# Rows of B and C one chunk ahead, softplus first on ScalarE, and two LayerNorms from one statistic, in a two-layer kernel with a state-space scan

**Profiler page.** The page is one execution under the profiler, slowest core; times in us unless marked ns, Lnnn a source line. Parts: engine busy times, 40 slices in busy tenths (PEclk is TensorE's granted clock), DMA queues, the critical chain, the costliest instruction groups (busy, mean ns, idle before and its releaser), DMA issues.

```text
span 5357.9 us, 67772 instructions
## 1 busy us (share of the span) xinstructions
PE 3859.4 (72%) x23040; PEld 2533.9 (47%) x23040; DVE 3446.6 (64%) x6145; ACT 2102.8 (39%) x3731; POOL 625.7 (12%) x484
## 2 busy tenths in 40 slices
PE   3577768686677777768676777767777777686766
PEld 2444536354363544536445364543635445364533
DVE  2357576665757657576575756657576575766757
ACT  1243344433345343344433444333353433444343
POOL 0001102011020100102011020100201011020111
PEclk7688888887888878888887887877888888888878
DMA  3111111011111111110111110111110111101100
GB/s 84 28 29 28 29 29 25 9 28 32 27 30 17 16 30 28 30 29 12 22 28 32 27 30 3 28 32 27 30 22 12 30 28 30 29 16 16 28 3 3
DMA packets 82081, 135.90 MB, mean 25 GB/s; under 512 B 14202, under 2 KB 75794, under 8 KB 76946
## 3 DMA queue, kind: packets, MB, share of 16 engines
q1 hardware_dynamic: 81684, 130.87, 15.4%
HBM read 87.83 MB, written 42.99 MB: 24 GB/s over the span
## 4 chain that ended last, share of the span: by engine, by line
PE 36%; issue 36%; DVE 15%; ACT 7%; POOL 3%; DMA 2%; SPq 1%; DVEq 0%; ACTq 0%; POOLq 0%
PE ps_bb L749 5%; DVE sb_hst L1099 4%; PE ps_am L568 4%; PE ps_sc L518 3%; PE ps_bc L725 2%; PE ps_sc L516 2%; PE ps_bc L726 2%; PE ps_bc L727 2%; PE ps_sc L543 2%; ACT sb_tmp L1382 2%; PE ps_am L570 1%; POOL sb_parts L1620 1%; PE ps_sc L541 1%; PE ps_bc L695 1%; ACT sb_brow L1473 1%
## 5 line engine op out<-in xcount | busy, mean ns | idle before, releaser
L703 PE MATMUL ps_bc<-sb_hst,sb_ident 128*128 128x512 f32 x1024 | 618.2, 735 | 257.8 <-DVE sb_hst L1108 256.9
L940 DVE TENSOR_REDUCE sb_mx<-ps_sc 128x4 f32<-128x1024 f32 (+1 forms) x384 | 463.2, 1222 | 479.3 <-PE ps_sc L518 474.9
L516 PE MATMUL ps_sc<-sb_mask_qk,sb_identb 128*128 128x128 bf16 x2048 | 451.4, 274 | 400.1 <-DMA sb_ks<-part_scratch 298.9
L1099 DVE TENSOR_TENSOR_SCAN sb_hst<-sb_da,sb_dbu 128x1024 f32<-128x1024 f32 x256 | 598.9, 2339 | 0.0
L1382 ACT ACTIVATE sb_tmp<-ps_sc 128x768 f32<-128x768 f32 x512 | 410.7, 810 | 363.4 <-PE ps_sc L549 358.2
L516 PEld LDWEIGHTS ps_sc<-sb_mask_qk,sb_identb 128*128 128x128 bf16 x2048 | 257.2, 127 | 483.5 <-DMA sb_ks<-part_scratch 233.7
L1630 POOL TENSOR_TENSOR sb_nb_acc<-sb_nb_acc,sb_brow 128x512 f32<-128x512 f32 x256 | 335.4, 1310 | 1202.6 <-ACT sb_brow L1517 1202.6
L518 PE MATMUL ps_sc<-sb_ks,sb_qs 72*128 72x256 bf16 (+1 forms) x2048 | 473.0, 319 | 0.0
L703 PEld LDWEIGHTS ps_bc<-sb_hst,sb_ident 128*128 128x128 f32 x1024 | 212.2, 224 | 493.8 <-DVE sb_hst L1108 329.8
L1125 DVE TENSOR_TENSOR sb_dbu<-sb_brow,sb_u 128x1024 f32<-128x1024 f32 x256 | 314.2, 1232 | 202.2 <-ACT sb_brow L1473 200.4
L679 PE MATMUL ps_bb<-sb_bcp,sb_pick 96*128 96x512 bf16 x512 | 228.6, 447 | 232.8 <-ACT sb_x_yn L1473 135.0
(11 more groups left out here) (206 smaller groups left out, 7708.5 us busy)
## 6 DMA issues: line engine op xcount, KB each, us to landing
part_scratch<-sb_parts SPq DMA_DIRECT2D x288, 128.0 KB, 2.4
sb_qs<-part_scratch SPq DMA_DIRECT2D x128, 256.0 KB
sb_ks<-part_scratch SPq DMA_DIRECT2D x128, 256.0 KB
sb_xin<-in_x SPq DMA_DIRECT2D x16, 256.0 KB, 2.9
sb_qs<-part_scratch SPq DMA_DIRECT2D x32, 128.0 KB
sb_ks<-part_scratch SPq DMA_DIRECT2D x32, 128.0 KB
out_y<-sb_nb_acc SPq DMA_DIRECT2D x16, 256.0 KB, 2.4
sb_da<-in_w SPq DMA_DIRECT2D x1, 1024.0 KB
```

What stands on the lines that cost most here:

```text
L516: mm(dst[:, (j + 1) * n - P:(j + 1) * n], identb[:, :], mask_qk[:, :], start=True, stop=False, skip_group_check=True)
L703: last = mm(bc.buf("y")[:, d * T:(d + 1) * T], ident[:, :], hsr.buf(use)[:, j * T:(j + 1) * T], start=False, stop=(g == NCH - 1 and j == 1))
L940: V.tensor_reduce(mx[:, 2 * s + qt, h0:h0 + 2 * T // n], sc.buf(use).rearrange("p (h k) -> p h k", k=n), AX.X, ALU.max, negate=True).then_ ...
L1099: V.tensor_tensor_scan(hsr.buf(use), dar.buf(use), dbr.buf(use), 0.0, ALU.mult, ALU.add)\
```

**Starting point.**

- time, median of 3: 5369.25 us
- the profiled execution: time, span: 5359.75 us, 5357.9 us
- PE busy: 3859.4 us (72%)
- DVE busy: 3446.6 us (64%)
- ACT busy: 2102.8 us (39%)
- POOL busy: 625.7 us (12%)
- granted TensorE clock, mean: 0.823
- chain that ended last: PE 36%, issue 36%, DVE 15%, ACT 7%, POOL 3%, DMA 2%

**Computes.**

```python
x = x + attention_rope(ln(x))               # 16 heads of 8, causal, q/k/v/o with biases
h = ln(x)                                   # the second block: its own norm, attention, experts
h = h + attention(layernorm(h) * ln1_w)     # norm of a norm
h = h + moe(layernorm(h) * ln2_w)           # 8 experts, 2 chosen, gelu
x = x + h
h = ln(x)                                   # the third block: a state-space layer
xn = layer_norm(h) * ln_g + ln_b            # norm of a norm
u, z = split(xn @ W_in.T);  u = silu(conv4(u) + conv_b)
dt_in, B, C = split(u @ W_x.T)              # 8, 16 and 16 wide
dt = softplus(dt_in @ W_dt.T + dt_bias)     # 256 channels
for t in range(256):                        # 16 states of each channel
    s = exp(dt[t] * A) * s + dt[t] * B[t] * u[t]
    y[t] = sum(s * C[t])
x = x + (h + ((y + u * D) * silu(z)) @ W_out.T)
x = x + moe_glu(ln(x))                      # 16 experts, 4 chosen, clipped glu
```

**Patch.** Three parts. (1) The spread and the copy of each row of B and C are placed one chunk earlier (`ROWS_FIRST`, `ROWS_AT`), the matmuls that start the sum (`start_y`) come before the first rows, and within the scan the sum of a chunk stays at the chunk's end. (2) In softplus, ScalarE takes Abs and Exp straight from PSUM ahead of the row copies, followed by Ln; the clamped value max(x + bias, 0) is made by VectorE; the rows and the decays follow. (3) Where two norms stand in a row, the second's statistic is worked out from the first's variance v: the second's variance is v / (v + eps), both roots come from one GpSimd instruction, and both results are made from the same input. `NEXT_AT` goes from 10 to 8, and VectorE's `second_part(0, 1)` moves behind the first product with B.

```diff
 SCORES_AT = [[6, 7], [8, 9], [10, 11], [12, 13], [14, 15]] + [[]] * (2 * NCH - 5)
-OUT_AT, NEXT_AT = 5, 10
+OUT_AT, NEXT_AT = 5, 8
 ATTEND_AT = [[2], [3], [4], [5, 6], [7], [8], [9], [10], [11], [12], [13], [14], [15]] + [[]] * (E1 - 13)
 OUT1_AT = 13
-ROWS = 4
+ROWS_FIRST = [(0, k) for k in range(4)] + [(1, 0), (1, 1)]
+ROWS_AT = [[(g + 1 + d, k) for k in ((0, 1) if d else (2, 3)) if g + 1 + d < NCH] for g in range(NCH) for d in range(ND)]
...
                 for g in (2, 3):
                     front(max_pass, 0, 1, g)
                 back(project_dt)
-                for g in (4, 5):
-                    front(max_pass, 0, 1, g)
+                front(max_pass, 0, 1, 4)
+                front(max_pass, 0, 1, 5)
+                back(start_y)
                 back(spread_row, 0, 0)
                 back(spread_row, 0, 1)
                 front(max_turn, 0, 1)
                 back(spread_row, 0, 2)
-                front(attend, 0, 0, 0)
                 back(spread_row, 0, 3)
-                back(start_y)
-                for g in range(1, 6):
+                for g in range(6):
                     front(attend, 0, 0, g)
+                    if 1 <= g <= 2:
+                        back(spread_row, 1, g - 1)
 
                 for c, (g, d) in enumerate(chunks):
-                    if g + 1 < NCH:
-                        back(spread_row, g + 1, 2 * d)
+                    for row in ROWS_AT[c][:1]:
+                        back(spread_row, *row)
                     for n in SCORES_AT[c]:
                         front(attend, 0, n // (H // 2), n % (H // 2))
-                    if g + 1 < NCH:
-                        back(spread_row, g + 1, 2 * d + 1)
+                    for row in ROWS_AT[c][1:]:
+                        back(spread_row, *row)
...
+
+            def statistics_twice(it, steps, src, stats, mv, ve, var):
+
+                for t in range(NT):
+                    last = V.bn_stats(stats[:, t, :], src[:, t, :])
+                steps.note(last)
+                dve.wait_ge(*steps.now(it))
+                V.memset(ve[:, :, :], 0.0)
+                for t in range(NT):
+                    last = V.bn_aggr(mv[:, t, :], stats[:, t, :])
+                steps.note(last)
+                dve.wait_ge(*steps.now(it))
+                steps.note(V.tensor_scalar(ve[:, 0, :], mv[:, :, 1], EPS, None, ALU.add))
+                dve.wait_ge(*steps.now(it))
+                steps.note(V.reciprocal(ve[:, 1, :], ve[:, 0, :]))
+                dve.wait_ge(*steps.now(it))
+                steps.note(V.tensor_tensor(ve[:, 1, :], ve[:, 1, :], mv[:, :, 1], ALU.mult))
+                dve.wait_ge(*steps.now(it))
+                V.tensor_scalar(ve[:, 1, :], ve[:, 1, :], EPS, None, ALU.add).then_inc(var.sem, 1)
+
+            def apply_twice(it, k, steps, src, once, twice, mv, rstd, rstd_s, norm):
+
+                dve.wait_ge(*rstd_s.at(it, k + 1))
+                steps.note(V.tensor_tensor(rstd[:, 1, :], rstd[:, 1, :], rstd[:, 0, :], ALU.mult))
+                dve.wait_ge(*steps.now(it))
+                for n, dst in ((1, twice), (0, once)):
+                    for t in range(NT):
+                        last = V.tensor_scalar(dst[:, t, :], src[:, t, :], mv[:, t, 0:1], rstd[:, n, t:t + 1],
+                                               ALU.subtract, ALU.mult)
+                    last.then_inc(norm.sem, 1)
...
+            def softplus_x(it):
+
+                dve.wait_ge(*bc.filled(it, "dt"))
+                for d in range(ND):
+                    dve.wait_ge(*spa_ready.at(it, d + 1))
+                    last = V.tensor_scalar(sp_x[:, d * T:(d + 1) * T], bc.buf("dt")[:, d * T:(d + 1) * T],
+                                           dt_bias[:, d:d + 1], 0.0, ALU.add, ALU.max)
+                last.then_inc(bc.sem_free("dt"), 1)
...
                 dve.wait_ge(*dve_b.now(it))
-                dve_b.note(V.scalar_tensor_tensor(out=sp_x, in0=sp_x, scalar=0.0, in1=sp_e,
-                                                  op0=ALU.max, op1=ALU.subtract))
+                dve.wait_ge(*bc.released(it, "dt"))
+                dve_b.note(V.tensor_tensor(sp_x, sp_x, sp_e, ALU.subtract))
...
-                back(stats_b, 0, x2)
+                back(statistics_twice, dve_b, x2, st_b, mv_b, ve_b, var_b)
                 front(maximum, 0, 0, 2)
-                back(apply_b, 0, x2, xl)
-                if b is not None:
-                    dve.wait_ge(*norm_b.at(b, 1))
-                back(stats_b, 1, xl)
+                back(apply_twice, 0, dve_b, x2, xl, nb, mv_b, rstd_b, rstd_s_b, norm_b)
                 front(maximum, 0, 0, 3)
-                back(apply_b, 1, xl, nb)
...
+                back(softplus_x)
                 front(maximum, 0, 1, 4)
                 front(maximum, 0, 1, 5)
                 back(softplus_w)
-                front(second_part, 0, 1)
                 back(softplus)
                 back(dt_u)
-
                 back(dt_b_u, 0)
+                front(second_part, 0, 1)
+
                 for c in range(len(chunks)):
...
                         front(residual, x1, ("proj", 0), x1)
-                        front(stats_a, 1, x1)
+                        front(statistics_twice, dve_a, x1, st_a, mv_a, ve_a, var_a)
                     if c == OUT_AT + 2:
-                        front(apply_a, 1, x1, xa)
-                        if a is not None:
-                            dve.wait_ge(*norm_a.at(a, 2))
-                        front(stats_a, 2, xa)
-                    if c == OUT_AT + 3:
-                        front(apply_a, 2, xa, xn)
+                        front(apply_twice, 1, dve_a, x1, xa, xn, mv_a, rstd_a, rstd_s_a, norm_a)
...
                 for d in range(ND):
-                    last = A(sp_x[:, d * T:(d + 1) * T], bc.buf("dt")[:, d * T:(d + 1) * T], ACT.Identity,
-                             bias=dt_bias[:, d:d + 1])
-                last.then_inc(bc.sem_free("dt"), 1)
-                act.wait_ge(*bc.released(it, "dt"))
-                act_steps.note(A(sp_e, sp_x, ACT.Abs))
-                act.wait_ge(*act_steps.now(it))
+                    A(sp_e[:, d * T:(d + 1) * T], bc.buf("dt")[:, d * T:(d + 1) * T], ACT.Abs,
+                      bias=dt_bias[:, d:d + 1]).then_inc(spa_ready.sem, 1)
+                act.wait_ge(*spa_ready.at(it, ND))
                 A(sp_e, sp_e, ACT.Exp, scale=-1.0).then_inc(spe_ready.sem, 1)
...
+                back(softplus_exp)
+                back(softplus_ln)
                 back(row_copy, 0, 0)
                 back(row_copy, 0, 1)
-                back(softplus_exp)
+                back(decays, 0, 0)
                 front(first_part, 0, 1)
-                front(exponent, 0, 0, 0)
-                back(softplus_ln)
                 back(row_copy, 0, 2)
                 back(row_copy, 0, 3)
+                back(decays, 0, 1)
+                front(exponent, 0, 0, 0)
                 front(exponent, 0, 0, 1)
-                back(decays, 0, 0)
+                back(row_copy, 1, 0)
                 front(exponent, 0, 0, 2)
-                back(decays, 0, 1)
+                back(row_copy, 1, 1)
...
                         back(decays, *chunks[c + 1])
-                    if g + 1 < NCH:
-                        back(row_copy, g + 1, 2 * d)
+                    for row in ROWS_AT[c][:1]:
+                        back(row_copy, *row)
                     for n in SCORES_AT[c]:
                         front(exponent, 0, n // (H // 2), n % (H // 2))
-                    if g + 1 < NCH:
-                        back(row_copy, g + 1, 2 * d + 1)
+                    for row in ROWS_AT[c][1:]:
+                        back(row_copy, *row)
...
 
-            def power(it, k, ve, rstd, var, rstd_s):
+            def power(it, k, ve, rstd, var, rstd_s, n):
 
                 pool.wait_ge(*var.at(it, k + 1))
-                G(rstd[:, :], ve[:, :], minus_half[:, :], ALU.pow).then_inc(rstd_s.sem, 1)
```

More of the change, by code:

```diff
@@ L146 @@
 ]
-STEPS_DVE_A, STEPS_DVE_B, STEPS_ACT = 16, 40, 2
+STEPS_DVE_A, STEPS_DVE_B, STEPS_ACT = 18, 42, 1
 PARTS_AT = {0: ((0, 1), (3, 4), (2,)), 1: ((1,), (2,), (0, 3))}
@@ L222, in build_program @@
         pick = sb("pick", [NPART * 2 * NS, 2 * NS], BF16)
-        minus_half = sb("minus_half", [P, NT])
+        minus_half = sb("minus_half", [P, 2, NT])
         xin, xn, xnT = sb("xin", [P, NT, C]), sb("xn", [P, NT, C]), sb("xnT", [P, T])
@@ L238, in build_program @@
         st_a, mv_a = sb("st_a", [P, NT, 6]), sb("mv_a", [P, NT, 2])
-        ve_a, rstd_a = sb("ve_a", [P, NT]), sb("rstd_a", [P, NT])
+        ve_a, rstd_a = sb("ve_a", [P, 2, NT]), sb("rstd_a", [P, 2, NT])
         x2_yn = sb("x2_yn", [P, 2, T])
@@ L261, in build_program @@
         st_b, mv_b = sb("st_b", [P, NT, 6]), sb("mv_b", [P, NT, 2])
-        ve_b, rstd_b = sb("ve_b", [P, NT]), sb("rstd_b", [P, NT])
+        ve_b, rstd_b = sb("ve_b", [P, 2, NT]), sb("rstd_b", [P, 2, NT])
         zs = upad[:, :, NC - 1:NC - 1 + S]
@@ L304, in build_program @@
```

(48 more changed lines are left out.)

**Effect.** Faster: a run takes 3.9% less time than it did.

The changed kernel takes 5160.32 us (median of 4 runs, 5158.23 to 5164.19), beside 5366.72 us of the kernel before. By the medians that is 206 us less, or 12.9 us for each of the 16 pairs; the ratio is given as 0.9608, 95% interval 0.9587 to 0.9629. The profiled execution has a span of 5159.4 us at a mean granted clock of 0.829.

The account below looks back on a forecast made before the run. TensorE's in-order attends were to bound the attention's chunks, VectorE's pace the scans after. Savings of 6 + 1.5 + 3.5 less 1 us, sixteen times 10, make 160 us: 5210 us, 5140 to 5300 in 8 cases of 10.

Parts of the forecast that it names:

- the row waits of 200.4 us: In chunks carrying attention, VectorE waits for a late row of B: 12.5 us a pair, not all gain.
- the next limit: TensorE's sixteen attends, in order, from before the first scan to the sixth: limits after 6 us or so saved.
- the first scan some 7 us earlier: At the scan's start, softplus loses a ScalarE pass and its place behind row copies; skip sum moves ahead: some 7 us.
- two norms from one statistic save 1.5 us of VectorE's time: In the chunks after the attention, about 1.5 us a pair saved on VectorE; nothing before the scan.
- the earlier second attention saves about 3.5 us a pair: Second attention starts two chunks earlier; TensorE's 3.86 us wait for the stacked keys loses about 3.5 us.
- The 1 us taken off for ScalarE's crowded order: Row copies and exponents now meet on ScalarE: 1 us a pair subtracted from the 11 us gain.
- The feared way to the other side: ScalarE's row copies and decays, ahead of the first exponents, hold the attends back: 5400 us; slower given 0.04.
- the forecast's 10 us a pair: Whole body: 6 + 1.5 + 3.5 = 11 us, less 1; sixteen times 10 is 160 us.

**Why the prediction was right in its direction and too small in its sum.**

The main cause of the gain is two things of like size. Spreading and copying the rows of B and C one chunk ahead takes 96 us off by itself (5276.59 us beside 5372.89): VectorE's waits for a row fall from 200.4 to 3.9 us, and the turn that starts the second attention comes 6.5 us sooner in a body. In a kernel with the new rows and softplus, single-statistic norms and the second attention's earlier start together take a further 121 us off (ratio 0.9834 without both, 0.9608 with both, of 5367 us). Of these two, the norms alone bring nothing (0.9836) and the earlier start alone 23 us (0.9791, with intervals that just touch). The whole change measured 5160.32 us, 206 us less; the forecast was 5210 us with a range of 5140 to 5300.

*That the row waits of 200.4 us are not all gain, and TensorE's attention work is the next limit.* Right. The waits fell to 4.5 us, and with the rows alone the kernel gained 96 us, 6.0 us a pair of the 12.5 us that VectorE had waited. Some 41 us of the rest came back where VectorE waits at the attention's normalise and some 35 where it waits for TensorE's scores, in part because these now wait longer for the second attention's keys (5.4 us beside 3.9). From first to sixth scan TensorE is now busy 32.58 of 33.80 us.

*That softplus and the skip sum bring the first scan some 7 us earlier, and that this and the rows save 6 us together.* The 7 us was measured as 6.3. The step that failed is that this is a part of the gain by itself: with the second attention starting at chunk 10 it is none. With the rows alone the kernel took 5276.59 us, with the rows and the new softplus 5283.13 us, the same within the intervals. After its first chunk VectorE reaches a normalise of the attention that needs TensorE's turn of the values; that comes when TensorE has done its attention steps, however early the scan began. The wait there grew from 174.1 to 266.0 us over the run. It is luck, then, that the 6 us forecast for both parts stand beside the 6.0 that the rows gave alone. In the full kernel, putting softplus back cost 28 us. Of that, 5.5 us lie in the last body, which carries no attention (118.6 us from norm to output with the old softplus, 113.1 with the new), and 1.4 us in each of the middle bodies, in several stretches; the cause of these stays open. As a size for the next limit the 6 us were too small: the rows alone shorten the way from the split of B and C to the seventh scan from 63.7 to 55.5 us, by 8.2. At the second attention's first masks, where TensorE waits for the keys, 6.4 us of it are left.

*That two norms from one statistic save 1.5 us of VectorE's time, and nothing before the scan.* Wrong as a mechanism. With the second attention's start (`NEXT_AT`) at chunk 10 and softplus and rows new, the kernel takes 0.9834 of the time before with two statistics and 0.9836 with one: nothing. Their worth is that the second norm is ready sooner. With them undone and NEXT_AT left at 8, the kernel took 5245.99 us, 86 us more, as TensorE stood at the second attention's turn for a norm that came at the end of that chunk, with the chunk's sum behind it in its order.

*That the earlier second attention saves about 3.5 us a pair, the wait for the stacked keys.* Right mechanism, and the wait was sized well; what hangs on it was left out. With NEXT_AT back at 10 alone the kernel took 5269.28 us, 109 us more, 6.8 us a pair, though the wait is only 4.0 us on average. The way from the last product to the output is 12.34 us beside 7.22, 5.1 more: the wait, and about 1 us in which TensorE does the same work at a lower clock. The way from the seventh scan to the last product is 56.63 us beside 54.99, 1.6 more.

The wait for the keys also explains why the parts need each other. With the start at chunk 10, the first masks come 36 us after the second attention's turn, in the kernel before and in each of the three with new rows. In those three they stand 120.3 us behind the split of B and C with the rows alone, 120.2 with softplus too, and 120.6 with softplus and the norms: however the work before it is arranged, TensorE waits there for the keys, 4.0 to 5.6 us on average. The start at chunk 8 brings the turn from 84.6 to 73.5 us behind the split and the masks to 114.4; there the masks wait for the last sum and no longer for the keys.

*The 1 us taken off for ScalarE's crowded order.* No row shows it as a loss of its own.

So the forecast's 10 us a pair stand beside 12.0 in the middle bodies (the mean over the second to fifteenth, between starts of VectorE's instructions): 8.2 up to the seventh scan, 0.8 from there to the last product, 3.9 to the output, and 0.9 given back in the rest (0.4 from norm to split, 0.5 from output to next norm). The parts do not add. Undone singly, rows, softplus, NEXT_AT and norms cost 142, 28, 109 and 86 us, 365 us in sum, for a whole of 206 (by the ratios to the kernel before, each costs 10 to 14 us more): with one of them missing, a part of what the others save ends in a wait. The feared way to the other side, ScalarE's copies and decays holding the attention back, was not seen: the way from the split to the seventh scan got shorter.

**What to carry to other kernels.**

In a program of fixed orders, before counting a long wait as gain, look for the next instruction in that engine's order that waits for the other engine, and take the gain only up to there. A producer's operation placed between long steps of other work (here a 0.38 us spread behind two attention steps) can be moved one consumer step ahead, if the buffers allow it: here that alone took 96 us off. When a transfer is started earlier, ask what its first instruction waits for: here the earlier start was worth 23 us without the shorter norm (ratio 0.9834 to 0.9791, with intervals that just touch) and, together with it, 121 us.

**What the runs showed of the hardware.**

TensorE's clock made a wait dearer than its length. With the norms undone, the four q and k matmuls behind the 3.14 us wait took 3.78 us, and the same four in the changed kernel, without that wait, 1.98 us. These are the stretches from the turn to the next sum, the kernel with the old norms first:

```profile
2630.84:2637.30 6.46, 5.68 (x16) 3.21 (x17) 0.81 (x2) 2.03 (x4) 0.00 (x0) 0.55 0.07 20
```

and the changed kernel:

```profile
2589.44:2593.50 4.06, 3.23 (x17) 2.04 (x17) 2.91 (x3) 2.38 (x5) 0.00 (x0) 1.00 0.00 0
```

The granted clock is 0.55 in the one, near its 1.2 GHz level, and 1.00 in the other, its 2.4 GHz level. Over the run these matmuls mean 1099 ns with the old norms and 702 ns with the new. After the wait for the keys it is the same: with the start at chunk 10, the granted clock over the 5.3 us from the first masks is 0.51 on average over the middle bodies, beside 0.96 in the changed kernel. By the Trainium skill, page "TensorE: Matmul & The Clock Gate", section "What's actually happening", the throttled state is the default and activity releases it; the trace agrees.

Softplus costs three loads of ScalarE's function tables, before Exp, Ln and the first decay, of 1.28 us each:

```profile
2518.68 1.28 ACT L1486 ACT_TABLE_LOAD   x1
...
2521.05 1.28 ACT L1490 ACT_TABLE_LOAD   x1
...
2526.43 1.28 ACT L1514 ACT_TABLE_LOAD   x1 [1.24 <-DVE sb_dt L1133]
```

The Trainium skill, page "ScalarE: Activation LUTs", section "What ACT_TABLE_LOAD costs", gives about 1283 ns for one; the trace agrees. Its section "Table sets: the hidden batching unit" has a set with both exp and ln; no run here shows that set in use, as a load stands before each change between the two.
